# Sixteen-wide heads: probabilities divided on GpSimd, values of two heads summed into one tile, z copied straight to the output product

## The diff under test

Sums from the exponentials, values of a sequence in one block.

The exponentials also write their row sums; VectorE takes four reciprocals per quad, and GpSimd multiplies the probabilities by them in place. The value tile holds pairs of heads as 48 columns (16 of the even head, 16 zeros, 16 of the odd head), in a ring of six sequences; the even head's product with its first 32 columns and the odd head's with its last 32 are summed into one tile of 32 rows. All 16 heads of a sequence are multiplied in one block, and what lies in PSUM then is z with its columns along the partitions, which ScalarE copies for the output product. The copy of the products, the transposes back and the second transposes are gone. PT has four buffers instead of two; transposes of probabilities come one step later; GpSimd's first residual and the last root of the feed-forward block before move into the run's steps.

```diff
-    n_V = n_end.place("nV", [P, 2, GB, H, ZW], F32)
+    n_V = n_end.place("nV", [P, VS, PAIRS, VW], F32)          # VS = 6, VW = 48
...
 def n_order():            # TensorE
-            order += n_quad("s", n) + n_seq("zt", n, 9) + n_quad("t", n, 2) + n_quad("pv", n, 3)
-            order += n_seq("zb", n, 7) + n_seq("o", n, 10) + n_fill_of(n) + n_following(n)
+            values = n_seq("pv", n, 7)
+            order += n_quad("s", n) + values + n_quad("t", n, 3) + n_seq("o", n, 8) + n_fill_of(n) + n_following(n)
...
 def n_order_pool():
-            order += n_quad("s", n) + n_seq("na", n, 11) + n_seq("ns", n, 14)
+            order += n_quad("ps", n, 1) + n_seq("ns", n, 13) + n_quad("s", n) + n_seq("na", n, 10)
+            order += ([("fr", 0)] if n == 4 else []) + ([("xb", 0)] if n == 8 else [])
...
+            elif kind == "ps":
+                pool.wait_ge(s["rec_done"], i + 1)
+                own = N.Pr[:, i % 4, :, :]
+                nc.gpsimd.tensor_tensor(own, own, N.rec[:, i % 4, :].unsqueeze(2).broadcast_to([P, QH, S]),
+                                        ALU.mult).then_inc(s["p_ready"], 1)
...
 def scores(n):
-                pe.wait_ge(s["p_ready"], n - 1)
+                pe.wait_ge(s["p_exp"], n - 1)
...
-        def values(n):
-            pe.wait_ge(*pt_ready(n))
-            for i in range(QH):
-                last = nc.tensor.matmul(ps[ZROWS * i:ZROWS * i + ZW, ZB5, q * S:(q + 1) * S], N.V[:, G % 2, b, 4 * q + i, :],
-                                        N.PT[:, n % 2, i, :], start=True, stop=True)
-        def back_z(B):
-            for q in range(4):
-                last = nc.tensor.transpose(bank[:, q * S:(q + 1) * S], N.zr[:, q, :], ident[:, :])
-        def transpose_z(B):
-            for ch in range(DC):
-                last = nc.tensor.transpose(ps[:, EB, ch * S:(ch + 1) * S], N.z[:, B % 2, ch * P:(ch + 1) * P], ident[:, :])
+        def values(B):
+            for n in range(4 * B + 2, 4 * B + 4):
+                pe.wait_ge(*pt_ready(n))
+            for ch in range(DC):
+                for odd in range(2):
+                    for i in range(4):
+                        q, j = divmod(8 * ch + 2 * i + odd, QH)
+                        at = (B % 2 * DC + ch) * S
+                        last = nc.tensor.matmul(ps[ZROWS * i:ZROWS * (i + 1), ZB, at:at + S],
+                                                N.V[:, B % VS, 4 * ch + i, HD * odd:HD * odd + 2 * HD],
+                                                N.PT[:, q, j, :], start=odd == 0, stop=odd == 1)
...
 # ScalarE
                     last = nc.scalar.activation(N.Pr[:, i % 4, j, :], ps[:, SB[i % 2], j * S:(j + 1) * S], ACT.Exp,
-                                                bias=negm[:, i % 4, j:j + 1])
-                last.then_inc(s["p_ready"], 1)
+                                                bias=negm[:, i % 4, j:j + 1], accum_out=N.sums[:, i % 4, j:j + 1])
+                last.then_inc(s["p_exp"], 1)
-            elif kind == "ze":
-                nc.scalar.activation(N.zr[:, :, :].rearrange("p a b -> p (a b)"), ps[:, ZB5, :],
-                                     ACT.Identity).then_inc(s["zr_ready"], 1)
-            elif kind == "zt":
-                act.wait_ge(s["zt_full"], i + 1)
-                nc.scalar.activation(N.zT[:, i % 2, :, :].rearrange("p a b -> p (a b)"), ps[:, EB, 0:D],
+            elif kind == "zc":
+                act.wait_ge(s["z_full"], i + 1)
+                nc.scalar.activation(N.zT[:, i % 2, :, :].rearrange("p a b -> p (a b)"), ps[:, ZB, i % 2 * D:(i % 2 + 1) * D],
                                      ACT.Identity).then_inc(s["zt_ready"], 1)
...
 # VectorE
-        def normalised(B):
-            nc.vector.reciprocal(N.rec[:, :].unsqueeze(2), zz[:, :, HD:ZW]).then_inc(s["rec_done"], 1)
-            nc.vector.tensor_tensor(N.z[:, B % 2, :].rearrange("p (h e) -> p h e", h=H), zz[:, :, 0:HD],
-                                    N.rec[:, :].unsqueeze(2).broadcast_to([P, H, HD]), ALU.mult).then_inc(s["z_ready"], 1)
+        def reciprocals(n):
+            v.wait_ge(s["p_exp"], n + 1)
+            nc.vector.reciprocal(N.rec[:, n % 4, :], N.sums[:, n % 4, :]).then_inc(s["rec_done"], 1)
```

More of the change, by code:

```diff
@@ L40 @@
 PAIRS = H // 2
-ZW = HD + 1
+VW = 3 * HD
+VS = 6
 RAW = 1024
@@ L148, in program @@
     n_XB = r1c.place("nXB", [P, GB, D], F32)
-    n_at = r2.end // 32 * 32 - 32 * KB - 2 * GB * H * ZW * 4
+    n_at = r2.end // 32 * 32 - 32 * KB - VS * PAIRS * VW * 4
     n_end = Region(nc, n_at, r2.end - n_at)
-    n_V = n_end.place("nV", [P, 2, GB, H, ZW], F32)
+    n_V = n_end.place("nV", [P, VS, PAIRS, VW], F32)
     n_km_at = n_end.at
@@ L771, in transposed_x @@
                 pe.wait_ge(N.s["g_evac"], n_filled(NGG - 1, NF - 1))
-                pe.wait_ge(N.s["z_ready"], NSEQS - GB - 1)
             if c.gelu and k == 2:
@@ L809, in up @@
                 pe.wait_ge(c.s["g_evac"], (g + 1) * DC + 2)
-            if first and u < 2 and not c.gelu:
-                pe.wait_ge(W.s["p_exp"], 2 * NP - 1 + u)
+            if first and u < 2:
+                pe.wait_ge(*((N.s["p_exp"], NQUADS - 1 + u) if c.gelu else (W.s["p_exp"], 2 * NP - 1 + u)))
             if first and u == 0:
@@ L1278, in ffn_pool, with ffn_last_root @@
         nc.gpsimd.memset(n_Km[0:6 * HD, :, :, :, :].bitcast(F32), 0.0).then_inc(zeroed, 1)
-        nc.gpsimd.memset(n_V[:, :, :, :, :], 1.0).then_inc(zeroed, 1)
-        with pool.Fori(1, NG) as g:
+        nc.gpsimd.memset(n_V[:, :, :, :], 0.0).then_inc(zeroed, 1)
+        with pool.Fori(1, NG - 1) as g:
             pool.wait_ge(s["ln_var"], g + 1)
             root()
+    def ffn_last_root(pool):
+        pool.wait_ge(F3.s["ln_var"], NG)
+        nc.gpsimd.tensor_tensor(rstd[:, 0:GB], veps[:, 0:GB], mhalf[:, 0:GB], ALU.pow).then_inc(F3.s["rstd_ready"], 1)
     def ffn_tensor_x(pe):
@@ L1599, in program @@
     N.r = m.place("nr", [P, 2, D], F32)
-    N.z = m.place("nz", [P, 2, D], F32)
     N.zT = m.place("nzT", [P, 2, DC, S], F32)
-    N.rec = m.place("nrec", [P, H], F32)
-    N.zr = m.place("nzr", [P, 4, S], F32)
-    N.PT = m.place("nPT", [P, 2, QH, S], F32)
+    N.sums = m.place("nsums", [P, 4, QH], F32)
+    N.rec = m.place("nrec", [P, 4, QH], F32)
+    N.PT = Region(nc, r1.start + 44 * KB, 8 * KB).place("nPT", [P, 4, QH, S], F32)
+    m.at = r2.start + 45056 + 64
     N.XT0 = pair(Region(nc, m.at, 8 * KB), "nXT0", [P, DC, GT])
@@ L1610, in program @@
     N.V, N.Km, N.Qs, N.XB = n_V, n_Km, n_Qs, n_XB
-    N.s = signals("n", "g_full g_evac xt_hi qk_hi ct_hi ct_ready ctx_loaded s_full s_max p_ready pt_full pt_even pt_odd z_full "
-                       "z_zeroed zr_ready zb_full rec_done z_ready zt_full zt_ready eps_added o_full r_done xb_ready ln_var rstd_ready x_done")
+    N.s = signals("n", "g_full g_evac xt_hi qk_hi ct_hi ct_ready ctx_loaded s_full s_max p_exp rec_done p_ready pt_full pt_even pt_odd z_full "
+                       "zt_ready eps_added o_full r_done xb_ready ln_var rstd_ready x_done")
     N.q_laid = [sem(f"n_q_laid{j}") for j in range(2)]
@@ L1619, in program @@
     SB = (0, 1)
-    TB, ZB5, EB = (2, 7), 3, 6
+    TB, ZB, EB = (2, 7), 3, 6
     ZROWS = 32
@@ L1659, in n_order_scalar @@
             later = n_following(n, 1)
-            order += n_quad("t", n, 2) + (later if n == NQUADS - 1 else []) + n_quad("s", n)
-            order += ([("me", 0)] if n == NQUADS - NQ + M_E_AT else []) + (later if n >= NQUADS else [])
-            order += n_seq("ze", n, 5) + n_seq("zt", n, 8) + n_fill_of(n) + (later if n < NQUADS - 1 else [])
+            order += n_quad("t", n, 3) + (later if n == NQUADS - 1 else []) + n_quad("s", n)
+            order += ([("me", 0)] if n == NQUADS - NQ + M_E_AT else []) + n_seq("zc", n, 7) + (later if n >= NQUADS else [])
+            order += n_fill_of(n) + (later if n < NQUADS - 1 else [])
         return order
@@ L1670, in n_order_vector @@
             shared = [f for f in later if f[0] in ("mx", "ml")]
-            back = n_seq("zn", n, 8) + n_quad("t", n, 2)
-            order += n_quad("s", n) + (shared + back if n == NQUADS else back + shared)
+            back = n_quad("t", n, 3)
+            order += n_quad("s", n) + n_quad("rc", n, 1) + (shared + back if n == NQUADS else back + shared)
             order += [("mv", 0)] if n == NQUADS - NQ + M_BIAS_AT else []
-            order += n_seq("nb", n, 16) + n_seq("ns", n, 14) + n_seq("na", n, 11)
+            order += n_seq("nb", n, 15) + n_seq("ns", n, 13) + n_seq("na", n, 10)
             order += n_fill_of(n - 1) + [f for f in later if f not in shared] + ([("fs", 0)] if n == 3 else []) + ([("fn", 0)] if n == 6 else [])
@@ L1693, in n_following @@
         return blocks + order if k == NQ else order + blocks
-    n_ring = [f for f in n_order() if f[0] in ("x", "k", "q", "v") or f[0] == "zb" and f[1] < NSEQS - GB - 1]
+    n_ring = [f for f in n_order() if f[0] in ("x", "k", "q", "v")]
     n_place = {f: F for F, f in enumerate(n_ring)}
@@ L1703, in n_bank @@
```

(92 more changed lines are left out.)

## The program it belongs to

```python
# fourth block (per head: 16 columns), band of 8 tokens on each side
attn = jnp.einsum('bhqd,bhkd->bhqk', q, k) * SCALE
attn = jnp.where(mask[None, None], attn, jnp.float32(-1000000000.0))
attn = jax.nn.softmax(attn, axis=-1)
out = jnp.einsum('bhqk,bhkd->bhqd', attn, v)
return out.reshape(b, n, c) @ Wproj + bproj
...
# fifth block: keys and values from a context of 128 columns, no mask
attn = jax.nn.softmax(jnp.einsum('bhqd,bhkd->bhqk', qh, kh) * scale, axis=-1)
out = jnp.einsum('bhqk,bhkd->bhqd', attn, vh)
return concat @ Wo + bo
...
x = _layernorm(x + _L1_attn_ref(...), axis=-1)
x = _layernorm(x + _L1_xattn_ref(...), axis=-1)
```

## The kernel as it stood

| | |
|---|---|
| time, median of 3 runs | 1546.05 us (1544.04 to 1547.38) |
| span of the profiled execution | 1543.5 us, within the times of the runs |
| busy in the whole span: TensorE, VectorE, ScalarE, GpSimd | 98%, 64%, 47%, 13% |
| chain that ended last, by engine | TensorE 90%, VectorE 7% |
| the run of 128 quads | from about 873 to about 1163 us |
| scores that start between 962.47 and 976.92 us (self-attention) | 6 quads in 14.45 us, 2.41 us each |
| scores that start between 1082.86 and 1098.41 us (cross-attention) | 8 quads in 15.55 us, 1.94 us each |
| granted TensorE clock from 920 us to 1170 us | full |
| the first attention's GpSimd multiply, 128x512 by reciprocals | 1.054 us each |

### Profiler output for the unedited kernel

The page is one execution under the profiler, slowest core; times in us unless marked ns, Lnnn a source line. Parts: engine busy times, 40 slices in busy tenths (PEclk is TensorE's granted clock), DMA queues, the critical chain, the costliest instruction groups (busy, mean ns, idle before and its releaser), DMA issues.

```text
span 1543.5 us, 28590 instructions
## 1 busy us (share of the span) xinstructions
PE 1508.3 (98%) x11018; PEld 1311.6 (85%) x11018; DVE 994.8 (64%) x2129; ACT 728.1 (47%) x1878; POOL 204.7 (13%) x217
## 2 busy tenths in 40 slices
PE   7999999899999999999899999999999999999997
PEld 7998998789999999988788877777777889999997
DVE  6777777864554545577666567788887464444546
ACT  4665666622222222223233367788885444444443
POOL 1322232310000000000200033212221300000001
PEclk9999999999999999999999999999999999999999
DMA  6000100011000101000000367679760000000001
GB/s 220 1 15 1 42 2 1 29 40 42 26 29 27 53 27 39 26 10 35 1 14 1 52 100 119 80 103 114 125 99 28 4 25 28 28 27 27 27 0 54
DMA packets 43480, 66.50 MB, mean 43 GB/s; under 512 B 4592, under 2 KB 34032, under 8 KB 43248
## 3 DMA queue, kind: packets, MB, share of 16 engines
q1 hardware_dynamic: 42944, 64.70, 20.2%
q10 hardware_dynamic: 432, 0.39, 0.2%
HBM read 36.24 MB, written 2.10 MB: 25 GB/s over the span
## 4 chain that ended last, share of the span: by engine, by line
PE 90%; DVE 7%; ACT 1%; issue 1%; DMA 1%; POOL 0%; DVEq 0%; ACTq 0%; POOLq 0%; SPq 0%
PE ps L85 24%; PE ps L86 23%; PE ps L87 22%; PE ps L1909 3%; PE ps L1923 3%; PE ps L397 2%; PE ps L1954 2%; PE ps L1899 2%; PE ps L422 2%; PE ps L409 2%; PE ps L1937 1%; PE ps L1896 1%; DVE X L1520 1%; PE ps L1945 0%; DMA nQs<-nQc_h 0%
## 5 line engine op out<-in xcount | busy, mean ns | idle before, releaser
L876 ACT ACTIVATE m2hT_h<-ps 128x512 fp32r<-128x512 f32 x128 | 76.7, 599 | 281.3 <-PE ps L87 281.2
L1011 DVE TENSOR_TENSOR m6hT_l<-m6h,m6hT_h 128x512 fp32r<-128x512 f32 x128 | 88.5, 691 | 165.0 <-ACT m6hT_h L874 165.0
L1013 DVE SCALAR_TENSOR_TENSOR m2hT_l<-ps,m2hT_h 128x512 fp32r<-128x512 f32 x128 | 88.4, 691 | 163.4 <-ACT m2hT_h L876 163.4
L873 ACT ACTIVATE m6h<-ps,m6b 128x512 f32<-128x512 f32 x128 | 88.2, 689 | 197.1 <-PE ps L87 193.2
L2039 ACT ACTIVATE nPr<-ps,negm 128x128 f32<-128x128 f32 x512 | 147.2, 384 | 22.0 <-DVE negm L2142 21.4
L87 PE MATMUL ps<-w_h,m6hT_l 128*128 128x256 f32 x512 | 144.4, 282 | 0.0
L85 PE MATMUL ps<-w_h,m6hT_h 128*128 128x256 f32 x512 | 143.4, 280 | 0.6 <-DVE m6hT_l L1011 0.6
L86 PE MATMUL ps<-w_l,m6hT_h 128*128 128x256 f32 x512 | 143.6, 281 | 0.0
L87 PE MATMUL ps<-m2w_h,m2hT_l 128*128 128x256 f32 x448 | 126.8, 283 | 0.0
L86 PE MATMUL ps<-m2w_l,m2hT_h 128*128 128x256 f32 x448 | 126.7, 283 | 0.0
L85 PE MATMUL ps<-m2w_h,m2hT_h 128*128 128x256 f32 x448 | 126.3, 282 | 0.0
(11 more groups left out here) (325 smaller groups left out, 4337.0 us busy)
## 6 DMA issues: line engine op xcount, KB each, us to landing
nKm<-nKc_h SPq DMA_DIRECT2D x64, 128.0 KB, 4.2
nQs<-nQc_h SPq DMA_DIRECT2D x62, 128.0 KB, 5.4
raw<-in_w_e1i SPq DMA_DIRECT2D x9, 512.0 KB, 3.2
raw<-in_w_e1o SPq DMA_DIRECT2D x9, 512.0 KB, 3.2
raw<-in_w_e6i SPq DMA_DIRECT2D x9, 512.0 KB, 3.2
raw<-in_w_e6o SPq DMA_DIRECT2D x9, 512.0 KB, 3.2
nKm<-nKc_l SPq DMA_DIRECT2D x32, 128.0 KB, 4.8
nQs<-nQc_l SPq DMA_DIRECT2D x31, 128.0 KB, 5.5
```

What stands on the lines that cost most here:

```text
L873: nc.scalar.activation(c.h32[:, u % 2, :], ps[:, u % 2, :], ACT.Gelu, bias=bias)
L876: nc.scalar.activation(c.hT[0][:, ch, :], ps[:, u % 2, :], ACT.Relu).then_inc(c.s["hi_ready"], 1)
L1011: last = nc.vector.tensor_tensor(c.hT[1][:, ch, :], c.h32[:, u % 2, :], c.hT[0][:, ch, :].bitcast(F32), ALU.subtract)
L1013: last = nc.vector.scalar_tensor_tensor(c.hT[1][:, ch, :], ps[:, u % 2, :], 0.0, c.hT[0][:, ch, :].bitcast(F32), ALU.max, ALU.subtract)
```

## Forecast, written ahead of the run

TensorE was taken to set the pace, ScalarE as next limit. Self-attention 13 us won, cross-attention 4 us lost, GpSimd waits about 4 us back: net 5 us faster, 1541 us, range 1524 to 1560 (faster 0.46, same 0.17, slower 0.37).

## Measured

Slower: a run takes 2.5% more time than it did.

The changed kernel takes 1583.97 us (median, 1581.69 to 1585.11) against 1545.38 us in the same comparison: the ratio is 1.0247, with a 95% interval of 1.0233 to 1.026. It is about 38 us slower. The profiled execution has a span of 1579.9 us, 36.4 us more than the one before. From the first scores to the last, the run of 128 quads took 273.6 us before (887.53 to 1161.13) and takes 305.4 us now (887.99 to 1193.43), so 31.8 of the 36.4 us lie in the run itself; 4.1 us lie behind it.

The account below looks back on a forecast made before the run.

Parts of the forecast that it names:

- TensorE loses about 0.3 us of work per quad: In the 128-quad run, transposes back, z transposes and merged value blocks leave TensorE: about 1.2 us per sequence, 0.3 per quad.
- the exponentials with sums take 0.37 us more per quad: On ScalarE, a set of four exponentials goes from about 1.0 us to 1.38 us, a gain of 0.37 us per quad.
- the 0.22 us that were forecast: ScalarE's net rise per quad: 0.37 us for the sums, less 0.15 us for the copy that goes.
- the waits for GpSimd cost about 4 us: In the run, waits for GpSimd, busy several microseconds at weight splits and residuals, give back about 4 us.
- the cross-attention would run at 2.0 us per quad and lose 4 us: 64 cross-attention quads: ScalarE's need rises to about 1.95 us against a pace of 1.94; 64 x 0.06 = 4 us lost.
- the self-attention would win 13 us: 64 self-attention quads: pace falls from 2.41 to 2.2 us per quad, 64 x 0.2 = 13 us won.
- the 2.2 us per quad that was forecast: Self-attention pace expected with TensorE's need at 2.1 us and ScalarE's at 2.06, both near full.
- The way to the other side that the prediction named: Three near-full engines wait in turn: cross-attention at 2.2 us, self-attention gains nothing; costs 16 us, near 1560 us; slower 0.37.
- VectorE stays about even: In the run, small reciprocals on VectorE replace the old reciprocal and product, so its work hardly changes.

## Looking back

### Why the prediction was wrong

The main cause of the 38 us is that the change puts GpSimd into the path of every quad's probabilities (a quad is four heads of one sequence, 128 of them in the run) while GpSimd still does its long jobs in one piece. While GpSimd splits weights, the probabilities wait for their multiply and the pipeline stops. With the long jobs cut into pieces of 256 columns, and all of the work kept, the kernel takes 1563.3 us instead of 1584.0: 20.6 us. The other part is the pace between the stops. With the output product one step later in TensorE's list as well it takes 1554.3 us, 9.0 us less, of which 7.1 lie in the self-attention. With the sums of the exponentials left out as well (the probabilities are then not divided by their sums) it takes 1539.3 us, 14.9 us less again and 6.6 us below the kernel before the change. The three together are 44.7 us; the gain of 6.6 us that is left is one without the price of the sums.

The prediction, step by step:

- That TensorE loses about 0.3 us of work per quad held nearly. A sequence's values are one block of 1.01 us from start to start (1049.76 to 1050.77 us) where four blocks of 0.34 us stood; that is 0.35 us, where the prediction had put 0.4 to 0.5 us without a row behind it. The six transposes of each sequence are gone, with slots of 0.49 and 0.22 us before. Together that is 1.06 us per sequence, 0.27 us per quad. TensorE's busy time per quad in the cross-attention fell somewhat less, from 1.99 to 1.81 us (all of 1.99 us before, 82% of 2.22 us after, from 1040 to 1130 us). It was not what set the pace any more.
- That the exponentials with sums take 0.37 us more per quad held: a set spans 1.51 us and the next instruction starts 1.40 us after it, against 1.15 and about 1.0 us. ScalarE's busy time per quad in the cross-attention rose from 1.78 to 1.98 us (89% of 1.99 and of 2.22 us, from 1040 to 1130 us), about the 0.22 us that were forecast. Leaving the sums out gained 17.5 us in the kernel as changed.
- That the waits for GpSimd cost about 4 us failed, and this is the step that missed by most: measured were 20.6 us. The prediction named the weight splits, but it took them as a few microseconds in all. Each pair of jobs that stood in GpSimd's list ahead of a quad's multiply held up that multiply for its whole length (5.2 us at 966 us), then three multiplies had to be made up, and behind the idle time TensorE ran at the lower clock (after 5.4 us of idle time up to 906 us its products of 512 columns started 0.43 us apart, against 0.23 us ahead of it). Quads 0 to 8 lost 5.9 us and quads 32 to 40 lost 9.1 us; before the change no probabilities stood behind these jobs.
- That the cross-attention would run at 2.0 us per quad and lose 4 us failed. It ran at 2.22 us (106.7 us for 48 quads, 95.7 before), a loss of 11 us in 48 quads. The step that failed is taking ScalarE's busy time (1.95 us per quad forecast, 1.98 measured) plus a little as the pace: ScalarE was busy for 26.6 of 30 us (from 1070 us) and waited for the rest, most of it for VectorE's maxima (12.4 us from 1040 to 1160 us), which in turn waited for TensorE's scores (15.3 us). Two places of this round were tried. With the output product, which waits for z's copy, one step later the 48 quads took 105.2 us, and with GpSimd's jobs in pieces as well 106.6 us; the wait went over to the exponentials. With the sums left out they took 99.9 us, and on top of both other edits 97.4 us. So the longer exponentials account for 6.8 to 9.2 of the 11 us. In the kernel before, the same sums cost these quads only 2.5 us; that the new order of the lists makes them dearer is the reading that fits, and which place in it does so isn't shown.
- That the self-attention would win 13 us failed. As changed it took 163.5 us against 148.6; without the stops it took 147.6 us, and 140.5 us once the output product came a step later as well, which is the 2.2 us per quad that was forecast. The starting point was too high, too: the sampled stretch ran at 2.41 us per quad, the whole half at 2.32 (148.6 us for 64).
- The way to the other side that the prediction named, three nearly full engines that wait for one another at 2.2 us per quad in the cross-attention, fits what happened there: none of the three was full, and the pace was 2.22 us. Its price of 1560 us is close to the 1563.3 us of the kernel with the jobs in pieces; what it left out is the stops.
- That VectorE stays about even was nearly so: from 1040 to 1130 us it is busy for 78% of 2.22 us per quad after, 1.74 us, and was busy for 87% of 1.99 us before, 1.73 us. One of its instructions got longer. The last step of the layer norm takes 404 ns in the median before, and 775 ns after (mean 547 to 722 ns); in the kernel before one that met a weight split on GpSimd took 2.42 us. Where it met a multiply of GpSimd, it ended about 0.15 us behind that multiply: the one at 930.72 us took 774 ns, beside a multiply of 1.04 us that had begun at 930.30 us. By the Trainium skill, page "GPSIMD Engine Reference", section "Specifications", GpSimd shares its SBUF interfaces with VectorE, with contention for, among others, VectorE's instructions in a two-port performance mode; the traces agree, with 775 ns beside a multiply of GpSimd against 404 ns. Worked out from the means, that is 28 x 0.175 = 4.9 us of VectorE's time in the run; no run took it away alone.

What stays open: with jobs in pieces, output product later and no sums, the cross-attention still takes 97.4 us for 48 quads against 95.7 before, though TensorE has 4 us free in 30. TensorE is busy for 26.2 us there, VectorE for 25.2 and ScalarE for 24.3; the longest wait of ScalarE is the one for VectorE's maxima (17.9 us from 1040 to 1160 us), and nothing that shortens it was tried. GpSimd's residuals (128x1024, 2.37 us each) stayed in one piece in every run, so what they cost isn't known. How much of the first stop was the wait for the DMA of the weights, and how much the job itself, isn't separated either.

### What to carry to other kernels

When work moves to an engine with free time, look not only at its busy share but at its longest job and at what stands behind that job in its list: an engine that was busy for 13% of the time held up the whole pipeline for 5 us at a time, and cutting its jobs into pieces gave 20.6 us back with all of the work kept. When the engine that set the pace is relieved, the next one need not reach its own busy sum; follow one round through the lists and see whether an instruction waits for something that another engine is told to do only a step later. Moving such an instruction helps only where nothing else holds the round: one step later for the output product won 5.9 us in the self-attention and 1.5 us in 48 quads of the cross-attention. Sums taken by the way cost an extra instruction for each activation here. In the old order that was 0.7 us in the self-attention, where ScalarE had slack, and 5.9 us in the whole kernel; in the new one it was 14.9 to 17.5 us.

### What the runs showed of the hardware

The read of the sums is an instruction of its own, 212 ns each, of which about 0.09 us a piece shows in the distance between exponentials (0.25 us without; 0.34 us with, from 181.16 to 181.50 us in the first attention).

TensorE's clock could fall where no stop was. In the kernel with pieces and the later output product, one block of values ran at each level, as its timeline and its stretches of 4 us show:

```profile
1044.70 1.08 PE L1936 MATMUL ps<-nPT,nV 128*32 128x128 f32 x32
...
1054.40 1.94 PE L1936 MATMUL ps<-nPT,nV 128*32 128x128 f32 x32
```

```profile
1044.00:1048.00 4.00, 4.00 (x52) 3.40 (x51) 2.78 (x6) 3.85 (x18) 3.89 (x3) 1.00 0.27 70
1048.00:1052.00 4.00, 3.27 (x21) 2.65 (x19) 3.04 (x8) 2.67 (x14) 1.91 (x2) 1.00 1.05 132
1052.00:1056.00 4.00, 2.93 (x37) 2.53 (x37) 2.92 (x8) 3.58 (x20) 2.64 (x5) 0.61 0.39 83
```

The same block of 32 takes 1.94 us instead of 1.08, and the granted clock of that stretch is 0.61: part of it at the lower of the two levels, 1.2 GHz. Ahead of it TensorE had been idle for 1.23 us, waiting for VectorE's part of a projection (at 1053.07 us), and for 0.57 us before that. By the Trainium skill, page "TensorE: Matmul & The Clock Gate", section "What's actually happening", the clock knows just these two states, 1.2 and 2.4 GHz; the trace fits that, with 1.94 against 1.08 us for the same work.

The same two idle times, 0.57 and 1.23 us, also stood ahead of the block of values 36 us later, and that block ran at the full clock:

```profile
1086.94 0.51 PE L1910 MATMUL ps<-nKm,nQs 96*128 96x256 f32 x2 [0.57 <-ACT nPr L2028]
...
1089.12 0.36 PE L86 MATMUL ps<-wA_h,nCT_h 128*128 128x256 f32 x1 [1.23 <-DVE nQc_l L2062]
...
1089.89 1.08 PE L1936 MATMUL ps<-nPT,nV 128*32 128x128 f32 x32
```

With the pieces alone TensorE was busy for 24.5 of 30 us from 1070 us, no more than here (25.0), and its granted clock was 1.00 from 1040 to 1130 us. So a TensorE with gaps can run at the lower clock for a while, where it stayed at the full one from 920 to 1170 us in the kernel before, which left it hardly any; which gaps bring the clock down isn't shown. In the run with pieces and the later output product, two of the six blocks of eight quads between 64 and 112 took 18.4 and 18.3 us, the third of their kind 17.0 us. These two are the ones in which the clock fell (granted 0.61 from 1052 to 1056 us and 0.57 from 1124 to 1128 us). At 17.0 us each the 48 quads would have taken about 103.9 us, an estimate, instead of 106.6: a TensorE that is relieved can so lose part of what it saves.
